# Key tiles and expert weight transposes moved beside the scores of an attention and expert layer

## The edit

Only 5 of the 16 key tiles are turned in the prologue; the others, and all 16 groups of expert weights (before: 7), are turned at steps of the score stage through `misc`, and copied out by VectorE. The split keys of all blocks stay in a buffer of their own, which the expert weights take over. The two copies of the high key part become one VectorE instruction with a repeated read. The projections get two sets of PSUM banks. ScalarE normalises blocks 1 to 3 and copies v, GpSimd adds its bias. The residual's bias is added block by block during the scores. The code of the rare path with wide norms is adapted and not shown.

```diff
-EARLY_W = 9
+EARLY_K = 5
...
-at_step(2, "small_weights", 0)
-for _j in range(NB):
+at_step(FIRST_STEP[4], "small_weights", 0)
+for _j in range(1, NB):
     at_step(FIRST_STEP[_j] + 1, "mask_table", _j)
-for _w in range(EARLY_W, W_GROUPS):
-    at_step(FIRST_STEP[2 * NG + 1 + (_w - EARLY_W) // 4] + 5 + (_w - EARLY_W) % 4, "expert_weights", _w)
+for _t in range(EARLY_K, NT):
+    at_step(FIRST_STEP[_t - EARLY_K] if _t < 9 else FIRST_STEP[4 + (_t - 9) // 2] + 1 + 5 * ((_t - 9) % 2), "k_tile", _t)
+for _w in range(W_GROUPS):
+    at_step(FIRST_STEP[4 + _w // 2] + 4 + 4 * (_w % 2) if _w < 8 else FIRST_STEP[6 + _w // 4] + 5 + 2 * (_w % 4),
+            "expert_weights", _w)
...
-        q_ps, k_ps, v_ps = (banks[:, c, :].rearrange("p (i n) -> p i n", i=TB) for c in range(3))
-        kt_bf = [banks[:, 3 + c, :].bitcast(BF16).rearrange("p (c n) -> p c n", c=H // 2) for c in range(2)]
-        wt_ps = [banks[:, 5, :], pv[:]]
+        q_ps, k_ps, v_ps = ([banks[:, 3 * b + c, :].rearrange("p (i n) -> p i n", i=TB) for b in range(2)] for c in range(3))
+        kt_bf = pv[:].bitcast(BF16).rearrange("p (c n) -> p c n", c=H // 2)
...
-        kst = early[:, 0:TB * H * ROWS].bitcast(BF16).rearrange("p (b i h r) -> p b i h r", b=2, i=TB, h=H)
...
-        w1T = sb("w1T", [P, E, F], F32)
-        w2T = sb("w2T", [P, E, FT, D], F32)
+        w12 = sb("w12", [P, 2 * E * F], F32)
+        w1T = w12[:, 0:E * F].rearrange("p (e f) -> p e f", e=E)
+        w2T = w12[:, E * F:2 * E * F].rearrange("p (e f d) -> p e f d", e=E, f=FT)
+        kst = w12[:].bitcast(BF16).rearrange("p (b i h r) -> p b i h r", b=NB, i=TB, h=H)
...
+            def v_bias(b):
+                pool.wait_ge(v_copied, b + 1)
+                v_b = v_op[:, TB * b:TB * b + TB, 0:H * VC].rearrange("p i (h c) -> p i h c", c=VC)[:, :, :, 0:HD]
+                nc.gpsimd.tensor_tensor(
+                    v_b, v_b, bias_sb[:, 1, :].rearrange("p (o h d) -> p o h d", o=1, d=HD).to_broadcast([P, TB, H, HD]),
+                    ALU.add).then_inc(v_ready, 1)
+            pool.wait_ge(bias_in, 48)
             for b in range(NB):
                 if b >= 2:
                     pool.wait_ge(summed, b - 1)
-                pool.wait_ge(qv_copied, b + 1)
+                pool.wait_ge(q_copied, b + 1)
                 q_b = q_sb[:, TB * b:TB * b + TB, :]
                 nc.gpsimd.tensor_tensor(sq[:, b % 2, 0], q_b, q_b, ALU.mult).then_inc(q_squared, 1)
+                if b < NB - 1:
+                    v_bias(b)
             pool.wait_ge(norms_ready, 1)
             nc.gpsimd.partition_all_reduce(nmax[:, 1, :, :].rearrange("p c h -> p (c h)"),
                                            nmax[:, 0, :, :].rearrange("p c h -> p (c h)"),
                                            P, RMAX).then_inc(nmax_ready, 1)
+            v_bias(NB - 1)
...
-            pool.wait_ge(xn_ready, NB)
-            pool.wait_ge(bias_in, 48)
-            nc.gpsimd.tensor_tensor(x_sb[:], x_sb[:], bias_sb[:, 2:3, :].to_broadcast([P, NT, D]),
-                                    ALU.add).then_inc(xbo_ready, 1)
+            pool.wait_ge(xn_first, 1)
+            pool.wait_ge(xn_ready, NB - 1)
+            for b in range(NB):
+                pool.wait_ge(pv_done, FIRST_STEP[NG * b + 1] + 2)
+                x_b = x_sb[:, TB * b:TB * b + TB, :]
+                nc.gpsimd.tensor_tensor(x_b, x_b, bias_sb[:, 2:3, :].to_broadcast([P, TB, D]), ALU.add).then_inc(xbo_ready, 1)
...
+            def norm_block(b):
+                act.wait_ge(stats_ready, 1)
+                if b >= 2:
+                    act.wait_ge(xn_turned, b - 1)
+                for i in range(TB):
+                    t = TB * b + i
+                    ins = nc.scalar.activation(xn[:, b % 2, i, :], x_sb[:, t, :], ACT.Identity,
+                                               bias=mean_rs[:, t:t + 1], scale=rs[:, 1, t:t + 1])
+                ins.then_inc(xn_ready, 1)
+            def kv_block(b):
                 act.wait_ge(qkv_done, b + 1)
                 if b >= 2:
                     act.wait_ge(summed, b - 1)
...
+                rows = kst[:, b].rearrange("p i h r -> p (i h) r")
+                if b == 0:
+                    act.wait_ge(zeros_ready, 1)
+                nc.scalar.activation(sq[:, b % 2, 1], k_ps[b % 2], ACT.Square)
+                nc.scalar.copy(rows[:, :, HI0:HI0 + HD], k_ps[b % 2].rearrange("p i (h d) -> p (i h) d", d=HD)
+                               ).then_inc(k_high, 1)
+                if b == 0:
+                    act.wait_ge(zeros_ready, 2)
+                nc.scalar.copy(v_op[:, TB * b:TB * b + TB, 0:H * VC].rearrange("p i (h c) -> p i h c", c=VC)[:, :, :, 0:HD],
+                               v_ps[b % 2].rearrange("p i (h d) -> p i h d", d=HD)).then_inc(v_copied, 1)
+            def k_operand(t):
+                act.wait_ge(k_turned, t + 1)
+                nc.scalar.copy(k_op[:, :, P * t:P * t + P], kt_bf).then_inc(kop_ready, 1)
...
             norm_copy(0)
-            weights(0, 1)
-            k_highs(0)
-            weights(1, 3)
+            norm_block(1)
+            kv_block(0)
             norm_copy(1)
-            weights(3, 4)
-            k_highs(1)
+            norm_block(2)
+            kv_block(1)
             norm_copy(2)
-            weights(4, 5)
-            k_operand(0, 2)
-            k_highs(2)
-            k_operand(2, 4)
+            norm_block(3)
+            k_operand(0)
+            kv_block(2)
             norm_copy(3)
...
+            k_operand(1)
+            kv_block(3)
+            for t in range(2, EARLY_K):
+                k_operand(t)
...
-            def qv_block(b):
-                tiles = slice(TB * b, TB * b + TB)
+            def q_block(b):
                 dve.wait_ge(qkv_done, b + 1)
-                nc.vector.scalar_tensor_tensor(out=q_sb[:, tiles, :], in0=q_ps, scalar=SCALE,
+                nc.vector.scalar_tensor_tensor(out=q_sb[:, TB * b:TB * b + TB, :], in0=q_ps[b % 2], scalar=SCALE,
                                                in1=bias_sb[:, 0:1, :].to_broadcast([P, TB, D]),
...
+                                               op0=ALU.mult, op1=ALU.add).then_inc(q_copied, 1)
             def split_k(b):
                 dve.wait_ge(k_high, b + 1)
-                rows = kst[:, b % 2].rearrange("p i h r -> p (i h) r")
+                rows = kst[:, b].rearrange("p i h r -> p (i h) r")
                 left = by_head(rest)
-                nc.vector.tensor_tensor(left, by_head(k_ps), rows[:, :, HI0:HI0 + HD], ALU.subtract).then_inc(k_left, 1)
-                nc.vector.tensor_copy(rows[:, :, MID0:MID0 + HD], rows[:, :, HI0:HI0 + HD])
-                nc.vector.tensor_copy(rows[:, :, R5:R5 + HD], rows[:, :, HI0:HI0 + HD])
+                nc.vector.tensor_tensor(left, by_head(k_ps[b % 2]), rows[:, :, HI0:HI0 + HD], ALU.subtract).then_inc(k_left, 1)
                 dve.wait_ge(k_left, b + 1)
-                step(nc.vector.tensor_copy(rows[:, :, HI1:HI1 + HD], left))
+                nc.vector.tensor_copy(rows[:, :, HI1:HI1 + HD], left).then_inc(k_mid, 1)
+                twice = rows[:, :, MID0:MID0 + 2 * (R5 - MID0)].rearrange("p a (c r) -> p a c r", c=2)[:, :, :, 0:HD]
+                nc.vector.tensor_copy(twice, rows[:, :, HI0:HI0 + HD].rearrange("p a (c r) -> p a c r", c=1)
+                                      .to_broadcast([P, TB * H, 2, HD]))
+                dve.wait_ge(k_mid, b + 1)
                 nc.vector.tensor_copy(rows[:, :, MID1:MID1 + HD], rows[:, :, HI1:HI1 + HD])
                 nc.vector.tensor_tensor(rows[:, :, R4:R4 + HD], left, rows[:, :, HI1:HI1 + HD],
                                         ALU.subtract).then_inc(k_split, 1)
-                dve.wait_ge(k_split, b + 1)
...
+            nc.vector.scalar_tensor_tensor(out=mean_rs[:, TB:NT], in0=mv[:, TB:NT, 0], scalar=-1.0, in1=rs[:, 1, TB:NT],
+                                           op0=ALU.mult, op1=ALU.mult).then_inc(stats_ready, 1)
             dve.wait_ge(bias_in, 48)
             step(nc.vector.tensor_scalar(bias_sb[:, 0, :], bias_sb[:, 0, :], SCALE, None, ALU.mult))
+            q_block(0)
+            split_k(0)
+            dve.wait_ge(consts_ready, 4)
+            nc.vector.tensor_copy(kidx[:], iota_i[:])
+            step(nc.vector.tensor_copy(eidx[:], iota_e[:]))
             dve.wait_ge(zeros_ready, 2)
-            qv_block(0)
-            split_k(0)
-            norm_block(2)
-            qv_block(1)
+            q_high(0)
+            head_norms(0)
+            q_block(1)
             split_k(1)
-            norm_block(3)
-            head_norms(0)
-            qv_block(2)
+            q_mid(0)
+            head_norms(1)
+            q_block(2)
             split_k(2)
...
+            q_low(0)
+            head_norms(2)
+            q_block(3)
             split_k(3)
-            head_norms(2)
             head_norms(3)
             dve.wait_ge(summed, NB)
             nc.vector.tensor_reduce(nmax[:, 0, :, :], norm2[:].rearrange("p c i h -> p c h i"), AX_X,
```

(115 more changed lines are left out.)

66 lines of the change are left out of this document (12 added, 54 removed).

## What the kernel has to compute

```python
x = x + attn(layernorm(x))     # q = (x@Wq + bq)*hd**-0.5, k = x@Wk, v = x@Wv + bv
                               # softmax(q k^T, allowed) v, then @Wo + bo
x = x + ffn(layernorm(x))      # softmax(x@gate_w^T), top 2 of 8 experts
# allowed: chunk(key) <= chunk(query) or key <= query + 50, chunk = pos // 100
# expert: gelu(x@w1^T + b1) @ w2^T + b2, weighted by its gate probability
```

## Baseline

| what | value |
|---|---|
| median of 3 runs | 548.46 us (547.23 to 548.69) |
| the profiled execution: its time, its span | 549.15 us, 547.3 us |
| TensorE, ScalarE, VectorE, GpSimd busy | 489.4, 446.1, 321.3, 54.1 us |
| exp of the scores, ScalarE | 316 x 1011 ns |
| values matmul, score matmul, TensorE | 1376 x 545 ns, 688 x 353 ns |
| copies of key tiles to `k_op`, ScalarE | 16 x 1055 ns |
| share of the chain of waits: TensorE, ScalarE, issue, VectorE | 43%, 23%, 9%, 5% |

### Its profile

How to read it: one execution, slowest core, us unless ns; L and a number is a source line. 1 busy time by engine, 2 the same in 40 slices (tenths; PEclk the granted TensorE clock), 3 DMA queues, 4 the chain that set the end, 5 groups by cost and what they waited for, 6 DMA issues and landing times.

```text
span 547.3 us, 8941 instructions
## 1 busy us (share of the span) xinstructions
PE 489.4 (89%) x3410; PEld 252.1 (46%) x3410; DVE 321.3 (59%) x703; ACT 446.1 (82%) x553; POOL 54.1 (10%) x53
## 2 busy tenths in 40 slices
PE   1965779799999999999999999998999899999995
PEld 1864222222322232321212222376788788888884
DVE  6787594665724564423232124289976776666665
ACT  1557579689899988999999999986788778787883
POOL 4110300000000006000001300393000000000000
PEclk9989599899999999999999999999999999999999
DMA  7502010000000200000000300011112111211210
GB/s 208 155 15 65 0 21 18 4 11 11 13 11 5 63 12 1 13 5 8 3 7 2 68 1 12 0 30 38 41 56 60 38 44 41 73 53 44 64 52 19
DMA packets 17740, 18.98 MB, mean 35 GB/s; under 512 B 2256, under 2 KB 11392, under 8 KB 17568
## 3 DMA queue, kind: packets, MB, share of 16 engines
q1 hardware_dynamic: 17696, 18.39, 12.3%
HBM read 15.17 MB, written 1.11 MB: 30 GB/s over the span
## 4 chain that ended last, share of the span: by engine, by line
PE 43%; ACT 23%; issue 9%; DVE 5%; POOL 3%; SPq 1%; DMA 0%; ACTq 0%; DVEq 0%
ACT probs L501 20%; PE pv L1091 13%; PE ring L1074 12%; PE pv L1053 8%; PE ring L1036 4%; POOL w_parts L432 2%; PE misc L881 2%; DVE probs L850 2%; ACT h_sb L513 1%; POOL w_parts L430 1%; ACT h_hi L518 1%; SPq L356 1%; PE misc L992 1%; PE misc L971 1%; PE misc L981 1%
## 5 line engine op out<-in xcount | busy, mean ns | idle before, releaser
L501 ACT ACTIVATE probs<-ring 128x1024 f32<-128x1024 f32 (+10 forms) x316 | 270.4, 1011 | 31.1 <-PE ring L1036 30.5
L1053 PE MATMUL pv<-probs,v_op 128*32 128x512 f32 (+11 forms) x1376 | 162.4, 545 | 10.5 <-DVE probs L850 10.0
L1036 PE MATMUL ring<-q_op,k_op 64*128 64x512 bf16 (+11 forms) x688 | 108.2, 353 | 14.3 <-ACT probs L501 7.0
L513 ACT ACTIVATE h_sb<-ring,b1T 128x512 f32<-128x512 f32 x128 | 80.9, 683 | 34.9 <-PE ring L1074 29.5
L875 DVE TENSOR_TENSOR h_lo<-h_sb,h_hi 128x1024 fp32r<-128x1024 f32 x64 | 79.9, 1257 | 37.9 <-ACT h_hi L518 37.9
L850 DVE TENSOR_TENSOR probs<-probs,mask 128x400 f32<-128x400 f32 (+11 forms) x76 | 50.6, 691 | 82.4 <-ACT probs L501 82.1
L1036 PEld LDWEIGHTS ring<-q_op,k_op 64*128 64x128 bf16 x688 | 27.3, 94 | 146.3 <-ACT probs L501 121.3
L1074 PE MATMUL ring<-x_parts,w_parts 128*128 128x512 f32 x384 | 92.5, 390 | 0.0
L1091 PE MATMUL pv<-h_hi,w_parts 128*128 128x512 f32 x248 | 83.6, 398 | 4.8 <-issue 3.3
L1074 PEld LDWEIGHTS ring<-x_parts,w_parts 128*128 128x128 f32 x384 | 71.9, 188 | 15.9 <-issue 1.0
L518 ACT CAST h_hi<-h_sb 128x1024 fp32r<-128x1024 f32 x64 | 67.2, 1051 | 2.0
(11 more groups left out here) (127 smaller groups left out, 331.9 us busy)
## 6 DMA issues: line engine op xcount, KB each, us to landing
gb<-gates_dram SPq DMA_DIRECT2D x32, 256.0 KB, 3.2
raw<-in_L_ffn_w_dram SPq DMA_DIRECT2D x16, 256.0 KB, 2.9
sums<-o_sb SPq DMA_DIRECT2D x128, 16.0 KB
x_sb<-_attn_hidden_states_dram SPq DMA_DIRECT2D x4, 256.0 KB, 4.1
limrow<-limit_dram SPq DMA_DIRECT2D x1, 1024.0 KB, 10.0
out_dram<-x_sb SPq DMA_DIRECT2D x4, 256.0 KB, 2.4
wqkv<-in_L_attn_Wq_dram SPq DMA_DIRECT2D x1, 64.0 KB, 3.5
wqkv<-in_L_attn_Wk_dram SPq DMA_DIRECT2D x1, 64.0 KB, 3.3
```

Source lines behind the costliest of these rows:

```text
L501: nc.scalar.activation(to, of, ACT.Exp).then_inc(ring_drained, 1)
L513: ins = nc.scalar.activation(h_sb[:, m % 2, f, :], ring[:, s % 3, k, :], ACT.Gelu_apprx_tanh, bias=b1T[:, FT * (m % E) + f:FT * (m % E) + ...
L1036: ins = nc.tensor.matmul(to, k_op[rows, 2 * g + c, P * kt:P * kt + P], q_op[rows, u % 2, c, c0:QB], start=True, stop=True, tile_position=( ...
L1053: ins = nc.tensor.matmul(pv[32 * k:32 * k + 32, c0:QB], v_op[:, kt, col:col + 32], probs[:, n % 3, k, c0:QB], start=(kt == 0), stop=(kt == ...
```

## On the chip

Change in run time: +1.4%.

The changed kernel takes 555.53 us (median of 4 runs, 554.98 to 556.31) against 547.97 us for the kernel before beside it: a ratio of 1.0139, 95% interval 1.0117 to 1.0162. It is slower by about 7.6 us. The profiled execution has a span of 554.3 us, the one before 547.3 us. TensorE runs as many instructions as before (3410) and is busy for about as long (486.5 for 489.4 us); what differs is the idle time.

What follows compares the result with a forecast made beforehand. The prologue was taken to hold back the scores, with TensorE and VectorE near full beside them: 548.5 - 6.5 - 2.5 + 7.6 = 547.1 us, shaded by 1.6 to 545.5 us, between 539.5 and 551.0 us.

Steps and rivals of the forecast that it cites:

- the scores start 6.5 us earlier: Prologue: eleven key tiles and nine weight groups leave, copies move to ScalarE, PSUM banks double; first score matmul 6.5 us sooner.
- the 1.6 us by which the forecast was shaded to the faster side: Whole kernel: sum of 547.1 us lowered to 545.5 us, since turns can fill the waits of the masked steps.
- the way from there to the first scores: Prologue, norm-maxima reduction to first score matmul: one reduction over partitions, flag, query guards, one operand copy; 7 us that stay.
- the cut residual addition: First masks: the 4.51 us GpSimd addition, cut in four and placed later, stops slowing three masks; 2.5 us gained.
- the turns: Beside the scores: twenty more TensorE turns, sixteen at 0.35 us and four in short first units at 0.5 us; 7.6 us lost.
- The way to a slower end that I named: Each turn costs its full 0.66 us and TensorE's clock stays low longer; 13 us against 9 gained, 552.5 us; slower had 0.24.

## Review

### Why the prediction was wrong

The measured outcome: the change makes the kernel 1.39% slower (95% interval 1.17% to 1.62%), about 7.6 us (555.53 for 547.97 us). The forecast was 545.5 us, 3 us faster than before. Its sum was 6.5 us won in the prologue, 2.5 us won by cutting GpSimd's residual addition, and 7.6 us lost to turns beside the scores.

**The main cause** of the longer time is where the moved weight groups were put. Units 5 to 7 of the score stage took 44.7 us before and 52.3 us after, 7.6 us more, as much as the whole kernel lost; six groups stand there. With all sixteen groups still beside the scores, but none of them in these three units, the units fell from 51.2 to 45.4 us and the kernel from 551.1 to 547.1 us (both with the key tiles back in the prologue and a short rare path). TensorE and VectorE pass one scratch bank to and fro in a fixed order, and these units also hold a projection, a normalisation, the logits and the gates. A weight group in the same step or the one before makes in-order TensorE wait for VectorE's copy (0.85 us in the trace), and the scores behind it come late (ScalarE idle for 2.09 us). A group cost about 1 us there (1.07 us with five key tiles beside them, 0.98 us without) and under 0.1 us in unit 4, where the kernels with four groups and with none had the same clock. Taken away alone, the six groups gave back 6.4 of the 7.6 us (units 5 to 7 took 45.9 us) and the five key tiles 1.1 us (51.2 us). The 0.7 us by which these units stayed longer than before when both were gone are all in unit 5: a quarter of the residual addition on GpSimd now runs there, and a VectorE operation on four elements per partition took 0.87 us beside it, where it had taken 0.17 us.

**The step that failed: "the scores start 6.5 us earlier."** They start 1.1 us later, a miss of 7.6 us. The loss beside the scores had been forecast at 7.6 us, and this gain was to pay for most of it. Without the 1.6 us by which the forecast was shaded to the faster side, the sum was 1.4 us faster than before; the measured 7.6 us slower is 9.0 us off, and this step is 7.6 us of it. It failed in two places of about the same size. The reduction of the norm maxima came 2.7 us earlier and not 6.5 us. And the way from there to the first scores, which the prediction took as fixed (it calls it 7 us; from start to start it is 7.7 us), grew to 11.5 us. What the runs showed in its place:

- The work that left TensorE and ScalarE was not on the path. TensorE's last projection did follow the one before it by 5.1 us, where it had been 7.9 us, as forecast. But VectorE's work on the blocks came every 6.3 to 7.0 us: its query copy of the last block ran at 38.61 us, although TensorE's projection for it had ended about 34.2 us. With all sixteen key tiles turned in the prologue again, and a short rare path, the scores started at 50.87 us, 3.8 us earlier than with five (1.7 us of it is an earlier first block, 9.69 for 11.39 us). I had read the late last projection as the fault of those copies.
- Giving work to GpSimd slowed VectorE. The value bias on GpSimd stretched VectorE's doubled-row copy from 0.41 to 1.49 us in three of four blocks; without the bias the norm maxima were reduced 3.1 us earlier (40.01 for 43.12 us) and the kernel took 552.2 for 555.5 us. The Trainium skill's page "SBUF — State Buffer", section "Who interferes with whom", says that VectorE's fast copies and casts and GpSimd share a port pair, held by whoever issues first for its whole instruction. By that rule, the trace agrees: the copy was issued at 21.11 us, after the bias at 20.86 us, and ended only after it.
- GpSimd's three fills in a row, now at 5.46 us, held a four-element VectorE operation for 3.51 us, and the first block was normalised at 11.39 instead of 8.56 us. In another order of the fills it was 9.32 us; the time of that kernel alone (554.8 us) doesn't prove a gain.
- The reduction over partitions took longer from its input to VectorE's next operation, 46.84 us after an input that starts at 43.12 us, 3.7 us, where before it was 2.3 us. VectorE had the input ready at 44.12 us, and GpSimd began at 46.28 us. In all seven kernels with the change GpSimd was idle for 5.6 to 5.9 us between its last square of the queries and this reduction, put down to "issue"; in the kernel before it was idle there for 6.4 us, the last of it waiting for VectorE. So GpSimd may need this long before such a reduction, whatever VectorE does; then the last query copy, with the square behind it, sets when the reduction comes, and not the norm maxima. The mask table that VectorE now writes beside it is the other candidate. No run tells them apart, and the cause stays open.
- Code that never runs cost time. Since not all tiles are ready early, the rare path had to turn all sixteen again, which made the jumped-over branch longer. With all key tiles early and this code left in, TensorE had no instruction until 52.64 us, 2.9 us after its operand was ready, and again until 56.12 us, and the kernel took 555.7 us; with only this code removed, the scores began 6.4 us earlier and it took 551.1 us. In the changed kernel itself the visible part is 1.1 us. The Trainium skill's page "Runtime: NRT & Kernel Launch", section "Instruction fetch mechanics", says that a taken branch whose target lies outside the fetched window stalls until its page is fetched. The first pause agrees; what made the second, six transposes later, is open.
- The emptier prologue lowered TensorE's clock: 0.50 of full speed from 45 to 54.6 us, where before it was 1.00, so the query operand's turn took 1.03 instead of 0.62 us. One key tile also stood ahead of the first scores, about 1 us.

**Right in mechanism, the size not isolated: the cut residual addition.** Three masks had taken 5.47 us beside it, 4.24 us of it the first alone; now that one takes 0.67 us and all three 2.1 us. Afterwards unit 0 was 3.9 us shorter, and units 1 to 3 were 1.9 us longer, unit 1 by 1.2 us also in the kernels without key tiles there; 2 us were left of 2.5. Part of the 3.9 us has other causes, as unit 0 also lost a small weight turn and a mask table, and its granted clock was 0.67 for 0.55. No run puts the addition back alone.

**Near in sum, by luck, and wrong in distribution: the turns.** I took 0.35 us for each of sixteen and 0.5 us for four, 7.6 us. The score units from 4 on grew by 6.7 us together. But a key tile cost 0.2 us or less, a weight group 1.07 us in units 5 to 7, and four groups in unit 4 or 8 a few tenths together. I had averaged TensorE's busy share over 39 us instead of asking, step by step, who uses the scratch bank next.

The way to a slower end that I named was 552.5 us, with each of twenty turns at its full 0.66 us, 13 us together, and a clock that stays low for longer. Only parts of it happened. TensorE did wait in order for that bank, but in few places, and the turns cost about half of the 13 us. The clock was low for longer, from 38.1 to 62.0 us where before it was from 54.4 to 68.0 us, but most of that lay ahead of the scores, and unit 0 had more of the full clock than before. What made the end slower than even this was a prologue that gained nothing. Experts and store took 1.3 us more (192.22 for 190.96 us); there TensorE ran at a granted clock of 0.50 for 3.4 us, which the kernel before did not, and with the key tiles back in the prologue and the long rare path, without such a stretch, this part took 191.01 us. What brings the stretch about is open.

### What to carry to other kernels

Before work is moved out of a stage, ask which chain ends that stage: work that fits beside it costs nothing, as the eleven key tiles did here, and moving it out can even slow what follows by letting the clock fall. A turn through a shared scratch bank is priced by its neighbours in the fixed order, not by its length, so put it in steps whose neighbours don't use the bank. And before an addition goes to GpSimd, look at what VectorE copies at that moment.

### What the hardware showed that I had not expected

- A VectorE operation on four elements per partition took 3.51 us beside three GpSimd fills in a row (1.81, 0.31 and 1.49 us). Whether it is caught depends on about 0.2 us: issued at 5.29 us, ahead of the first fill, it took 0.17 us, and a later one was caught for 1.92 us only.
- In the kernel with all key tiles early, code in a branch whose body never runs delayed the first scores by 6.4 us (57.30 for 50.87 us) and the kernel by 4.6 us, with a second pause of 2.66 us in the middle of a group of eight transposes.
- The repeated read costs nothing by itself: one copy of 1024 elements per partition took 0.41 us in the last block, where two copies of 512 had taken 0.28 and 0.29 us.
- GpSimd stood idle for 5.6 to 5.9 us ahead of its reduction over partitions in all seven kernels with the change, with its input ready 1.9 to 2.2 us before the end of that time.
